# A Mamba and mixture-of-experts layer on eight cores: other places for the expert branch among the steps of the scan

**Profile.** The page is one execution under the profiler, slowest core; times in us unless marked ns, Lnnn a source line. Parts: engine busy times, 40 slices in busy tenths (PEclk is TensorE's granted clock), DMA queues, the critical chain, the costliest instruction groups (busy, mean ns, idle before and its releaser), DMA issues.

```text
span 118.7 us, 1128 instructions; the slowest of 8 cores (114.5 to 118.7 us)
## 1 busy us (share of the span) xinstructions
PE 97.9 (82%) x249; PEld 43.2 (36%) x249; DVE 95.9 (81%) x153; ACT 72.3 (61%) x177; POOL 70.1 (59%) x99
## 2 busy tenths in 40 slices
PE   3999999899999999989719993965880299999950
PEld 2445434246433233423213331411210237666450
DVE  0456957779999999999999939399999999994340
ACT  1206187999999576999101599999608999400000
POOL 4343986351299896449499999998004486652000
PEclk9999988888888888888885687588555558888887
DMA  3984000029996005999991009100000000000011
GB/s 87 189 235 137 1 0 2 13 55 88 238 196 177 1 3 61 111 120 176 175 250 57 0 27 103 47 0 0 0 0 0 3 0 3 6 0 0 0 46 56
DMA packets 6071, 7.90 MB, mean 67 GB/s; under 512 B 2092, under 2 KB 3587, under 8 KB 6060
## 3 DMA queue, kind: packets, MB, share of 16 engines
q1 hardware_dynamic: 5752, 7.39, 32.6%
q10 hardware_dynamic: 308, 0.39, 1.0%
HBM read 7.47 MB, written 0.31 MB: 66 GB/s over the span
## 4 chain that ended last, share of the span: by engine, by line
PE 37%; ACT 22%; DVE 21%; issue 15%; POOL 1%; DVEq 0%; POOLq 0%
PE y L1167 11%; ACT w_decay L720 7%; ACT ring L736 6%; DVE bu L966 6%; DVE ring L985 5%; PE bu L1083 4%; DVE w_decay L975 3%; PE bu L1041 3%; PE bu L1050 2%; DVE dt L1008 2%; PE post_bank L1178 2%; PE pre_bank L1178 2%; PE pre_bank L1199 1%; PE post_bank L1199 1%; DVE hid L991 1%
## 5 line engine op out<-in xcount | busy, mean ns | idle before, releaser
L661 POOL TENSOR_TENSOR hc<-ring,C_all 128x512 f32<-128x512 f32 x31 | 39.0, 1271 | 22.5 <-DVE ring L985 22.4
L985 DVE TENSOR_TENSOR_SCAN ring<-ring,w_decay,bu 128x512 f32<-128x512 f32 x32 | 39.6, 1263 | 4.0 <-ACT ring L736 2.1
L1167 PE MATMUL y<-hc,early_s 128*128 128x512 f32 x64 | 41.9, 766 | 0.0
L736 ACT ACTIVATE ring<-dt,early_s 128x512 f32<-128x512 f32 x32 | 20.7, 709 | 0.1
L966 DVE TENSOR_TENSOR bu<-dtu,spread 128x512 f32<-128x512 f32 x32 | 20.4, 683 | 0.0
L1056 PE MATMUL spread<-split_BC,pick 128*128 128x512 bf16 x16 | 6.9, 452 | 14.1 <-DVE bu L966 14.1
L1167 PEld LDWEIGHTS y<-hc,early_s 128*128 128x128 f32 x64 | 14.3, 237 | 11.5 <-issue 9.7
L729 ACT ACTIVATE w_input<-dt,early_s 128x76 f32<-128x76 f32 (+7 forms) x32 | 12.7, 398 | 4.6 <-DVE w_decay L975 4.6
L975 DVE TENSOR_TENSOR_SCAN w_decay<-w_decay,w_input 128x228 f32<-128x228 f32 (+3 forms) x8 | 11.4, 1469 | 0.1
L1056 PEld LDWEIGHTS spread<-split_BC,pick 128*128 128x128 bf16 x16 | 1.6, 103 | 24.3 <-DVE bu L966 22.3
L720 ACT ACTIVATE w_decay<-dt,early_s 128x56 f32<-128x56 f32 (+7 forms) x32 | 10.2, 400 | 0.0
(11 more groups left out here) (178 smaller groups left out, 148.1 us busy)
## 6 DMA issues: line engine op xcount, KB each, us to landing
C_all<-BC_rows SPq DMA_DIRECT2D x8, 512.0 KB, 12.2
late_s<-late SPq DMA_DIRECT2D x1, 704.0 KB
B_near<-BC_rows SPq DMA_DIRECT2D x1, 392.0 KB, 11.8
B_deep<-BC_rows SPq DMA_DIRECT2D x1, 300.0 KB, 5.1
x_tok<-x SPq DMA_DIRECT2D x1, 256.0 KB, 4.4
out<-x_tok SPq DMA_DIRECT2D x2, 128.0 KB, 2.7
B_near<-BC_rows SPq DMA_DIRECT2D x1, 224.0 KB, 7.2
early_s<-early ACTq DMA_DIRECT2D x1, 192.0 KB, 3.3
```

The costliest lines, as they stand in the source:

```text
L661: pool.tensor_tensor(hc[:, k % HC_SLOTS, :], ring[:, k % RING, :], C_all[:, n % C_SLOTS, :], ALU.mult).then_inc(S["hc_done"], 1)
L736: act.activation(ring[:, k % RING, :], dt[:, h, OWN], ACT.Exp, scale=A[:, h * NS + s:h * NS + s + 1]).then_inc(S["dA_done"], 1)
L985: dve.tensor_tensor_scan(ring[:, k % RING, :], ring[:, k % RING, :], bu[h][:, :], enters, ALU.mult, ALU.add).then_inc(S["h_done"], 1)
L1167: pe.matmul(y[k % DC][:, :], ident, hc[:, k % HC_SLOTS, :], start=False, stop=False, skip_group_check=True).then_inc(S["hc_used"], 1)
```

**Starting point.**

| | us |
|---|---|
| time, median of 3 runs | 119.61 (119.46 to 119.81) |
| time of the profiled execution | 120.71 |
| its span, slowest core (core 0) | 118.7 |
| spans of the eight cores | 114.5 to 118.7 |
| busy in the span: TensorE / VectorE / ScalarE / GpSimd | 97.9 / 95.9 / 72.3 / 70.1 |

**Computes.**

```python
def _mamba_fwd(x, W_in, conv_w, conv_b, W_x, W_dt, b_dt, A_log, D, W_out):
    u, z = jnp.split(jnp.einsum('bld,ed->ble', x, W_in), 2, axis=-1)
    u_c = silu(causal_depthwise_conv(u, conv_w) + conv_b)          # 256 channels, 4 taps
    dt_r, Bm, Cm = jnp.split(jnp.einsum('bld,ed->ble', u_c, W_x), [8, 24], axis=-1)
    dt = softplus(jnp.einsum('blr,dr->bld', dt_r, W_dt) + b_dt)
    A = -jnp.exp(A_log)                                           # 256 x 16 states
    def step(h, inp):
        dt_t, u_t, B_t, C_t = inp
        h = jnp.exp(dt_t[..., None] * A) * h + (dt_t * u_t)[..., None] * B_t[:, None, :]
        return h, jnp.einsum('bds,bs->bd', h, C_t)
    y = lax.scan(step, h0, xs) + u_c * D
    return jnp.einsum('bld,ed->ble', y * silu(z), W_out)

def ffn(x):                                                       # 8 experts, top 2, hidden 64
    scores = sigmoid(x @ gate_W) * route_scale
    gate_full = normalised top-2 scores, scattered to the 8 experts
    h = gelu(jnp.einsum('bsd,edh->bseh', x, W1) + b1)
    y = jnp.einsum('bseh,ehd->bsed', h, W2) + b2
    return jnp.einsum('bse,bsed->bsd', gate_full, y) + gelu(x @ Ws1 + bs1) @ Ws2 + bs2
```

**Patch.** The step numbers in three of the dicts are changed; no instruction is added or removed. TensorE issues ffn2, ffn3 and the shared projection behind the sum of step 10 instead of 12, the transposed gates behind 14 instead of 16, and the gate products behind 15, 15, 18 and 19 instead of 17, 18, 20 and 20. The four sets of expert products, which stood behind the sums of steps 23, 24, 26 and 28, all stand behind the sum of step 21. ScalarE drains the transposed gates ahead of the decay of step 19 instead of 20, and computes the last group's window decays ahead of 20 instead of 19. VectorE applies the gates behind the scans of steps 17, 18, 20 and 21 instead of 21, 21, 22 and 23.

```diff
-PE_AT = {'x_dbl': 2, 'dt0': 4, 'dt1': 4, 'ffn0': 7, 'ffn1': 8, 'ffn2': 12, 'ffn3': 12, 'shared': 12, 'gatesT': 16, 'gate0': 17, 'gate1': 18, 'gate2': 20, 'gate3': 20, 'experts': (23, 24, 26, 28), 'flag': 30}
-ACT_AT = {'window1': 5, 'logits': 4, 'silu': 5, 'x_dbl': 10, 'dt': 13, 'window2': 15, 'gelu': 17, 'gates': 18, 'window3': 19, 'gatesT': 20}
-DVE_AT = {'route': 5, 'dt': 13, 'asked': 29, 'gate': (21, 21, 22, 23)}
+PE_AT = {'x_dbl': 2, 'dt0': 4, 'dt1': 4, 'ffn0': 7, 'ffn1': 8, 'ffn2': 10, 'ffn3': 10, 'shared': 10, 'gatesT': 14, 'gate0': 15, 'gate1': 15, 'gate2': 18, 'gate3': 19, 'experts': (21, 21, 21, 21), 'flag': 30}
+ACT_AT = {'window1': 5, 'logits': 4, 'silu': 5, 'x_dbl': 10, 'dt': 13, 'window2': 15, 'gelu': 17, 'gates': 18, 'gatesT': 19, 'window3': 20}
+DVE_AT = {'route': 5, 'dt': 13, 'asked': 29, 'gate': (17, 18, 20, 21)}
```

**Effect.** The kernel now needs 0.82% less time.

| | before | after |
|---|---|---|
| time, median of 20 runs | 119.62 us (118.73 to 120.95) | 118.52 us (118.02 to 119.89) |
| ratio | | 0.9918 (95% interval 0.9897 to 0.9938) |
| profiled execution, its time | 120.71 us | 118.38 us |
| span of its slowest core (core 0 in both) | 118.7 us | 116.4 us |

The kernel became faster by 0.8%, 1.1 us. The forecast was a gain of 3.3 us: 116.3 us, with 115.1 to 118.0 us as the range.

The account below looks back on a forecast made before the run. TensorE was taken to bound the end, VectorE the part before; 2.7 us from the last sums plus 1.2 us on VectorE, less 0.6 us for gate waits, gave 116.3 us, range 115.1 to 118.0 us.

Parts of the forecast that it names:

- the tail, booked at 2.7 us: End of the kernel on TensorE: with expert products moved earlier, the last state sum ends near 109.7 us instead of 112.4.
- beneath the long window scan: TensorE idles 5.55 us beneath the scan VectorE starts at 83.35 us; the expert sets, about 5.4 us, move into it.
- booked at 1.2 us less 0.6 us for gate waits: VectorE is 1.2 us shorter behind the window scan; 0.6 us is taken off for gate waits at a lower clock.
- waits for decays: VectorE's waits before steps 19 (2.08 us) and 17 vanish; these 4 us are not booked, paying for gates and gate-product waits.
- The last projections' gelus: On ScalarE: the earlier projections release the gelus about 7 us sooner.
- gate 3: Must follow the sum of step 19, whose term GpSimd finishes about 80.1 us; applied near 82.2 us.
- The slow side: TensorE stays at its lower clock: about 0.65 us more on three sums, some 2 us at the end, giving 120.5 us.

**Why the forecast had the right direction and three times the size.**

**The main cause.** At the clock at which most cores run, the tail of the kernel before, from the end of VectorE's last term to the end of the last state sum, was 2.5 to 2.7 us, and 1.83 us of it remained even with no expert products at all. The change took the tail to 1.83 us, a gain of 0.8 us where 2.7 us were booked. With the products back at their old steps the kernel took 119.39 us instead of 118.52 us and the tail was 2.7 to 3.0 us on seven of eight cores; with the products left out of the kernel before, it took 118.72 us against 119.80 us, and the tail was again 1.83 us.

**The step that failed: the tail, booked at 2.7 us.** The prediction took the slowest core of one profiled execution, read 4.24 us from VectorE's last term to the last sum there, and took 2.7 us of it off a median. That core had a clock of 0.81 from 14 to 63 us and again from 97 us, and its state sums were 1.05 us apart. Cores 2 to 5 of the same execution had 1.00 outside the stretches behind a stall, sums 0.86 us apart and tails of 2.54 to 2.70 us. A second trace gave the same: tails of 4.86 and 5.08 us on the two cores near 0.78, of 2.60 to 2.72 us on the other six. Two signs stood in the profile before: the view of the cores had four of eight at 0.88 to 0.91, and the profiled execution took 120.71 us where the median was 119.6 us. In 54 executions a core below 0.85 was the slowest in 14; where none was low, the median was 119.56 us before and 118.50 us after the change. On cores below 0.85 the mean span fell by 2.4 us (four cores after the change), on the others by 1.2 us.

**What the 0.8 us are.** The prediction spoke of the products as work in the way of the sums. That is half of it: TensorE was late at the full clock because of the products and a slow stretch together. It stood still for up to 7.9 us around the long window scan, and then ran the sums of steps 22 and 23 in 3.62 us and the first set in 1.6 to 1.9 us, at a granted clock of 0.51 over the 5 us behind the stall (the lower level, 1.2 GHz). Six added matmuls of zeros in the stall, with the products left where they were, had the clock at 1.00 before these sums, brought these times to 1.88 and 1.05 us and the tail to 1.83 us, and the kernel took 118.75 us instead of 119.80 us. That agrees with the Trainium skill, "TensorE: Matmul & The Clock Gate", Part 1: "the default state is throttled, and activity releases the throttle." With the products left out the slow stretch stayed, and the tail was 1.83 us as well. So to take away either was enough, and the 0.8 us are not a sum of two prices. The change does both: all four sets are done before the sum of step 22, and the first set runs in the slow stretch (1.87 us against 1.06 us for each of the others) while nothing waits for TensorE.

The prediction put the idle time "beneath the long window scan". On the core that it read, the scan ends at 89.46 us and the idle time is 88.69 to 94.24 us, so most of it lies behind the scan. What TensorE waits for is VectorE's product with B (L966): it releases the matmul that spreads a later B (L1056), and that stands in program order ahead of the sum of step 22. On a core at the full clock GpSimd had the term of step 22 ready at 92.70 us, and the sum began at 95.36 us. What that order costs was not tried.

To bunch the sets behind the stall changed nothing: all four behind step 23 gave 119.69 us against 119.77 us and a tail of 2.65 to 2.79 us, because TensorE ran without a wait from the stall to the last sum.

**VectorE, booked at 1.2 us less 0.6 us for gate waits, gave 0.55 us.** The net is right, and in part by luck. The part behind the long window scan came out as forecast: from its start to the last term 24.08 us before, with two gate passes in it, and 22.87 us after, 1.2 us less. The part ahead of it was forecast as unchanged, but for the 0.6 us. From the first scan to the window scan it was 52.0 us on core 0, which the prediction read, but 50.8 us on cores 2 and 4, where the `dt` sum took 1.3 instead of 2.2 us and the wait before step 17 was shorter; after the change it is 51.3 us on all. So it shrank on core 0 and grew by 0.45 us on cores 2 and 4: waits for decays of 3.66 us (core 4) became waits for gate products of 2.81 us, and two passes of 0.6 us came on top. On cores 3 and 5 it grew by 2.1 us, but there the window scan had taken 7.1 to 7.2 us and now takes 6.1 us. Over first scan to last term, the ten cores at 0.88 or above in two traces of the kernel before have 74.3 to 74.9 us, mean 74.7 us, against 74.15 us after: 0.55 us.

**The sum with these terms.** 0.8 us of tail and 0.55 us on VectorE are 1.35 us; the mean span of cores at 0.85 or above fell by 1.2 us and the median by 1.1 us; the rest of 0.15 to 0.25 us was not traced. The forecast was 2.7 + 1.2 - 0.6 = 3.3 us.

**What held.** The last projections' gelus came 6.7 to 7.6 us sooner, counted from the first scan of core 0, and VectorE's waits for decays, 3.99 us on core 0, went away, as forecast. The gate product for the last 128 hidden columns (gate 3) waited for the sum of step 19, whose term GpSimd finished at 80.9 us (80.1 us forecast, on a core that began its scans 1.6 us later), and was the longest of the gate waits, 1.37 us. The slow side, 120.5 us with TensorE at its lower level through the end, did not happen: behind the expert sets the clock stayed at 1.00 until after the last state sum. The clock was at 0.50 for part of the stretch from 69 to 79 us, ahead of the gates, on every core, and yet VectorE's stretch was 74.1 to 74.2 us on all eight.

**The rival.** The other account was that the tail did give 2.7 us on every core and that VectorE's waits for gate products took it back. It is refuted by the tails themselves and by the run with the products back at their old steps: that should have cost 2.7 us, to 121.2 us, and took 119.39 us. The waits are a cost of their own: with the gate passes one step later, in the changed kernel, it took 116.95 us (five runs, 115.8 to 117.6 us), 1.6 us less than the changed one, at the same tail of 1.83 us.

**What to carry to other kernels.**

Before a gain is read off one core, look at the clock of all cores and at whether the profiled execution's time is near the median. Here the time by which TensorE was late grew with a low clock, from 2.6 to over 4 us of tail, and the forecast gain with it.

When an engine stands still for several microseconds and is late afterwards, ask at what clock it runs behind the stall. Here either less work behind the stall or a full clock there removed the same 0.8 us, while another order of the same work behind the stall removed nothing.

A pass that waits for a product chained to another engine's last term may be worth moving one step later if its reader can wait; here that gained 1.6 us, although part of the 3.7 us won on VectorE came back as contention with GpSimd.

**What the runs showed of the hardware.**

- A third level of TensorE's clock beside 0.50 and 1.00: whole stretches at 0.81 on two, four, or no cores of an execution. With it one fp32 state sum moves the chain by 1.05 us instead of 0.86 us. The Trainium skill, "TensorE: Matmul & The Clock Gate", Part 1, states a peak-current limiter that takes a whole die to 13/16 of the clock, which is 0.81. The level agrees; the extent does not: cores 0 and 1 had it while cores 2 and 3 of the same die had 1.00, and in 18 executions it always came in pairs, once in both pairs of a die. That this limiter is the cause is not shown by a run. Why the kernel before met it in 38 of 432 cases and the changed one in 4 of 160 was not tried.
- The long window scans on VectorE, with both inputs in SBUF, and multiplies on GpSimd hold each other up: the two scans took 6.10 us apart from them and 7.36 us overlapped, the three multiplies 3.71 and 9.32 us. The Trainium skill, "SBUF — State Buffer", section "Who interferes with whom", states that "A DVE instruction with two SBUF inputs contends with a GpSimd instruction that reads SBUF". The trace agrees.
